# Keys and values before the output projection, and the next layer norm inside the gate chunks

**Profile.** One profiled execution on the slowest core, in us unless ns is written; L12 is line 12 of the kernel. 1 busy time (PEld: TensorE's weight loads), 2 busy tenths in 40 slices (PEclk: granted clock), 3 DMA queues, 4 the chain that ended last, 5 costly groups with the idle time before them and its releaser, 6 DMA issues.

```text
span 3942.5 us, 57861 instructions; the slowest of 8 cores (3903.3 to 3942.5 us)
## 1 busy us (share of the span) xinstructions
PE 3693.3 (94%) x17748; PEld 1617.8 (41%) x18104; DVE 1964.0 (50%) x2886; ACT 1672.9 (42%) x1859; POOL 1145.8 (29%) x1353
## 2 busy tenths in 40 slices
PE   3699999999999959999999899998999999999999
PEld 1333444444443324444444344443444444444444
DVE  4466666666666642222222225564555555555541
ACT  4598888888888831111221111212222121212220
POOL 0366666666666621211111111010101010110111
PEclk8899999999999979999999999999999999999999
DMA  9422322221011046888777855657575665747585
GB/s 222 104 33 35 63 41 63 42 61 38 12 38 33 17 149 169 229 245 227 208 204 224 229 160 166 173 185 159 184 210 162 200 180 173 198 154 177 155 235 155
DMA packets 328553, 563.23 MB, mean 143 GB/s; under 512 B 186816, under 2 KB 186816, under 8 KB 325696
## 3 DMA queue, kind: packets, MB, share of 16 engines
q0 software_dynamic: 90176, 332.97, 31.9%
q1 hardware_dynamic: 238080, 226.54, 20.8%
HBM read 480.78 MB, written 85.98 MB: 144 GB/s over the span
## 4 chain that ended last, share of the span: by engine, by line
PE 51%; DMA 4%; DVE 4%; SPq 2%; issue 1%; ACT 1%; DVEq 0%; ACTq 0%; POOLq 0%
PE psG L1188 17%; PE psU L1188 17%; PE psG L1208 6%; PE psU L1208 6%; PE psX L1240 4%; DMA xb<-x2s 2%; SPq L827 2%; DVE xb L1030 1%; DVE xb L1024 1%; PE psX L1257 1%; DVE bns L933 1%; DVE bns L934 1%; DMA wr<-wgu 1%; ACT xn L1127 0%; PE psX L1267 0%
## 5 line engine op out<-in xcount | busy, mean ns | idle before, releaser
L514 ACT ACTIVATE PT<-psL,negc 128x1024 bf16<-128x1024 f32 x745 | 805.9, 1113 | 98.6 <-PE psL L587 95.0
L1188 PE MATMUL psG<-lnT,wr 128*128 128x512 bf16 x3010 | 723.6, 380 | 55.4 <-DMA lnT<-xn 32.2
L1188 PE MATMUL psU<-lnT,wr 128*128 128x512 bf16 x3011 | 721.2, 380 | 3.2
L1048 DVE SCALAR_TENSOR_TENSOR hact<-psU,gb 128x512 bf16<-128x512 f32 x384 | 265.5, 691 | 812.7 <-ACT gb L1145 812.7
L1145 ACT ACTIVATE gb<-psG 128x512 bf16<-128x512 f32 x384 | 229.3, 597 | 1035.4 <-PE psU L1188 1035.3
L914 POOL DMA_DIRECT2D wr<-wgu x384 | 202.9, 528 | 1601.1 <-PE psU L1188 926.9
L587 PE MATMUL psL<-Q_all,K_fm 128*128 128x512 bf16 x1983 | 596.7, 380 | 27.0 <-ACT PT L514 13.4
L274 POOL TENSOR_TENSOR xa<-xa,PT 128x512 f32<-128x512 f32 x420 | 485.2, 1155 | 81.0 <-ACT PT L514 32.6
L1188 PEld LDWEIGHTS psG<-lnT,wr 128*128 128x128 bf16 x3072 | 300.2, 98 | 419.5 <-issue 61.8
L1188 PEld LDWEIGHTS psU<-lnT,wr 128*128 128x128 bf16 x3072 | 301.1, 98 | 364.0 <-issue 2.9
L602 PE MATMUL psO<-PT,Vt 128*128 128x512 bf16 x1447 | 434.4, 379 | 2.3
(11 more groups left out here) (164 smaller groups left out, 3983.6 us busy)
## 6 DMA issues: line engine op xcount, KB each, us to landing
wr<-wgu POOLq DMA_DIRECT2D x384, 512.0 KB, 4.2
wr<-wd POOLq DMA_DIRECT2D x192, 512.0 KB, 4.6
xa<-x SPq DMA_DIRECT2D x64, 512.0 KB, 7.0
xb<-x2s SPq DMA_DIRECT2D x64, 512.0 KB, 9.3
x1s<-xa SPq DMA_DIRECT2D x32, 512.0 KB, 3.4
xb<-x1s SPq DMA_DIRECT2D x32, 512.0 KB, 11.9
xr<-x1s SPq DMA_DIRECT2D x64, 256.0 KB, 9.5
x2s<-xr SPq DMA_DIRECT2D x64, 256.0 KB, 6.1
```

The costliest lines, as they stand in the source:

```text
L514: E.activation(PT[e % NPT][:, :], psL[e % 2][:, :], AF.Exp, bias=negc[b % 2][:, :], scale=1.0).then_inc(exp_ok, 1)
L1048: E.scalar_tensor_tensor(hact[:, hc * 512:(hc + 1) * 512], psU[k % 2][:, :], S127, gb[k % 2][:, :], ALU.mult, ALU.mult).then_inc(h_ok, 1)
L1188: i = E.matmul(ps[:, :], wr[m % NWR][:, o + c * 128:o + c * 128 + 128], lnT[:, c * 512:(c + 1) * 512], start=(c == 0), stop=(c == 7))
```

**Starting point.**

- time, median of 3 runs: 3940.68 us (3938.38 to 3946.45)
- the profiled execution's own time: 3944.12 us
- its span on the slowest core, core 0: 3942.5 us
- spans of cores 1 to 7: 3909.2, 3930.4, 3903.3, 3928.3, 3939.8, 3933.4, 3926.3 us
- mean granted clock of TensorE, cores 0 to 7: 0.977 to 0.986
- TensorE busy with matmuls: 3693.3 us, 94%
- VectorE busy: 1964.0 us, 50%
- ScalarE busy: 1672.9 us, 42%

**Task.**

```python
x = x + attention_a(ln(x))          # 8 query heads, one key and value head
x = x + ffn(ln(x))                  # silu(x Wg) * (x Wu), then Wd; int32 weights / 127
x = x + attention_b(ln(x))          # below
x = x + ffn(ln(x))                  # the same weights again

def attention_b(x):                 # quaternions: 256 of 4 numbers in a row
    keys = unit(x @ Wk.T + bk)
    values = x @ Wv.T + bv
    memory = cumsum(quat_mul(values, keys), axis=1)
    r = quat_mul(memory, conj(keys)) / sqrt(position)
    return x + (ln(r) * ln_g + ln_b) @ Wo.T + bo
```

**Change tried.** In the passes 7 to 14: TensorE and VectorE do `keyval` of the next block before `project` and `rest` of this one. ScalarE's root and normalising steps for the next block move from the end of the chunks into chunks 12 and 14 to 17, and their transposes ahead of those of `zT` in SyncE's queue, with the loads of x for the residual between them. The step `x * (1 + rstd) + bias` becomes a function of its own, `base`, done for four tiles before the residual of the first half. `norms`, `unit` and six of ten steps of `bound` come after `rest`, four of them after the residual of the second half. The waits follow the new order.

```diff
@@ -779,7 +779,7 @@
                     xb_at["B", i] = len(xb_at)
                 for p in range(NP):
                     one = norm_block(p)
-                    for use, s, b in ((p < 7, "B", p + 1), (mids(p), "r", p - 7), (one is not None, "1", one),
+                    for use, s, b in ((p < 7, "B", p + 1), (one is not None, "1", one), (mids(p), "r", p - 7),
                                       (mids(p), "2", p - 7)):
                         for i in range(4):
                             if use:
@@ -857,27 +857,27 @@
                             E.wait_ge(gu_ok, 24 * p + 24)
                             for i in range(4):
                                 turn("B", 4 * (p + 1) + i, lnT)
+                        if mids(p):
+                            b = p - 7
+                            for i in range(4):
+                                if fronts(p):
+                                    if i == 0:
+                                        E.wait_ge(kv_ps, 8 * (p - 6))
+                                    turn("1", 4 * (p - 6) + i, xnT)
+                                xload("e", 4 * b + i)
+                            if b:
+                                E.wait_ge(pj_ok, 4 * b)
+                            for i in range(4):
+                                turn("r", 4 * b + i, zT)
+                        for i in range(4):
+                            rstore(p, 0, i)
+                        for i in range(4):
+                            rload(p, 1, i)
                         if p == 5:
                             for i in range(4):
                                 xload("1", i)
                             for i in range(4):
                                 turn("1", i, xnT)
-                        if mids(p):
-                            b = p - 7
-                            if b:
-                                E.wait_ge(pj_ok, 4 * b)
-                            for i in range(4):
-                                turn("r", 4 * b + i, zT)
-                            for i in range(4):
-                                xload("e", 4 * b + i)
-                                if fronts(p):
-                                    if i == 0:
-                                        E.wait_ge(kv_ps, 8 * (p - 6))
-                                    turn("1", 4 * (p - 6) + i, xnT)
-                        for i in range(4):
-                            rstore(p, 0, i)
-                        for i in range(4):
-                            rload(p, 1, i)
                         if mids(p):
                             E.wait_ge(gu_ok, 24 * p + 24)
                             for i in range(4):
@@ -1017,12 +1017,15 @@
                         E.wait_ge(cu_ok, 2 * b + 1)
                         E.tensor_copy(carry_bf[0:1, :], carry[0:1, :]).then_inc(cu_ok, 1)
 
-                    def rest(t):
+                    def base(t):
                         xt = xbuf("e", t)
                         xl.wait(E, ("e", t))
                         E.wait_ge(r1p_ok, t // 4 + 1)
                         E.scalar_tensor_tensor(xt[:, :], xt[:, :], r1p[:, t:t + 1], bias[:, :],
                                                ALU.mult, ALU.add).then_inc(ts_ok, 1)
+
+                    def rest(t):
+                        xt = xbuf("e", t)
                         E.wait_ge(ts_ok, t + 1)
                         E.wait_ge(pj_ok, t + 1)
                         for ds in range(2):
@@ -1054,6 +1057,9 @@
                                     bound(b, i)
                                 if norm_block(p) and HM <= hc < HM + 4:
                                     xstats("1", 4 * norm_block(p) + hc - HM)
+                                if norm_block(p) and hc == HM + 6:
+                                    negmean("1", 4 * norm_block(p), 4, norm_block(p) + 1)
+                                    ones_plus(norm_block(p))
                                 if hc >= HM + 4:
                                     for i in range(3 * (hc - HM - 4), min(28, 3 * (hc - HM - 4) + 3)):
                                         retrieve(b, i)
@@ -1070,11 +1076,10 @@
                                           bass.AP(bcol, 0, [[8, 128], [1, 8], [0, 128]])).then_inc(bias_ok, 1)
                         if mids(p):
                             negmean("r", 4 * b, 4, b + 1)
-                        if norm_block(p):
-                            negmean("1", 4 * norm_block(p), 4, norm_block(p) + 1)
-                            ones_plus(norm_block(p))
                         if mids(p):
                             carry_on(b)
+                            for t in range(4 * b, 4 * b + 4):
+                                base(t)
                         for i in range(4):
                             residual(p, 0, i)
                         if p == 3:
@@ -1090,6 +1095,9 @@
                                 xstats("1", t)
                             negmean("1", 0, 4, 1)
                             ones_plus(0)
+                        if fronts(p):
+                            for t in range(4 * (p - 6), 4 * (p - 5)):
+                                keyval(t)
                         if mids(p):
                             for t in range(4 * b, 4 * b + 4):
                                 rest(t)
@@ -1097,14 +1105,15 @@
                                     negmean("2", t - 1, 1, t)
                             negmean("2", 4 * b + 3, 1, 4 * b + 4)
                         if fronts(p):
-                            for t in range(4 * (p - 6), 4 * (p - 5)):
-                                keyval(t)
                             norms(p - 6)
                             unit(p - 6)
-                            for i in range(NB0):
+                            for i in range(NB0 - 4):
                                 bound(p - 6, i)
                         for i in range(4):
                             residual(p, 1, i)
+                        if fronts(p):
+                            for i in range(NB0 - 4, NB0):
+                                bound(p - 6, i)
 
                 def scalar(E):
                     nl = 0
@@ -1149,6 +1158,14 @@
                                 E.wait_ge(mem_ps, t + 1)
                                 E.activation(vals[:, t % 4 * 1024:t % 4 * 1024 + 1024], psX[0][:, :], AF.Identity,
                                              bias=0.0, scale=rpos[:, t:t + 1]).then_inc(mem_ok, 1)
+                            if mids(p) and norm_block(p):
+                                f = norm_block(p)
+                                if hc == HM + 5:
+                                    root("1", 4 * f, 4)
+                                if HM + 7 <= hc < HM + 11:
+                                    t = 4 * f + hc - HM - 7
+                                    E.wait_ge(rstd_ok["1"], f + 1)
+                                    apply("1", t, xbuf("1", t)[:, :], f + 1)
                         if p < 7:
                             normal("B", 4 * (p + 1), p + 2)
                         if p == 3:
@@ -1161,8 +1178,8 @@
                             E.wait_ge(rstd_ok["r"], b + 1)
                             for t in range(4 * b, 4 * b + 4):
                                 apply("r", t, bb[:, t % 4 * 1024:t % 4 * 1024 + 1024], b + 1)
-                        if norm_block(p) is not None:
-                            normal("1", 4 * norm_block(p), norm_block(p) + 1)
+                        if p == 5:
+                            normal("1", 0, 1)
                         if mids(p):
                             for t in range(4 * b, 4 * b + 4):
                                 root("2", t, 1)
@@ -1219,6 +1236,8 @@
                         tl.wait(E, ("r", t))
                         if t % 4 >= 2:
                             E.wait_ge(x3_ok, t - 1)
+                        elif t // 4 < 7:
+                            E.wait_ge(kv_ok, 8 * (t // 4 + 2) - 1 + t % 4)
                         for ds in range(2):
                             h = slice(ds * 512, ds * 512 + 512)
                             for c in range(8):
@@ -1232,8 +1251,6 @@
                         for j, w in enumerate((Wk, Wv)):
                             if t % 4:
                                 E.wait_ge(kv_ok, 2 * t - 1 + j)
-                            elif t:
-                                E.wait_ge(x3_ok, t - 4 + 3 + j)
                             for ds in range(2):
                                 h = slice(ds * 512, ds * 512 + 512)
                                 for c in range(8):
@@ -1296,11 +1313,12 @@
                         if mids(p):
                             E.wait_ge(mem_ok, 4 * b + 4)
                             E.wait_ge(cu_ok, 2 * b + 2)
-                            for t in range(4 * b, 4 * b + 4):
-                                project(t)
                         if fronts(p):
                             for t in range(4 * (p - 6), 4 * (p - 5)):
                                 keyval(t)
```

(3 more changed lines are left out.)

**Effect.** Faster: a run takes 1.3% less time than it did.

The changed kernel takes 0.9866 of the time before, with a 95% interval of 0.9828 to 0.9904. On the 3941.47 us of the kernel before in the same comparison that is 3889 us (3874 to 3904), a gain of about 52 us. In many executions of both kernels one or both dies ran at a lower granted clock throughout; the ratio leaves them out and rests on two executions of the changed kernel (3881.2 and 3896.78 us), and as the profile of after is such an execution (spans 4041.9 to 4211.9 us, all-run median 4297.92 us), only stretches of it on cores at full clock are read.

A forecast was written before the change was run, and what follows sets the result against it. TensorE was taken as the bound in the last eight passes. Core 0: 3942 - 49 + 4, about 3897 us; core 5: 3940 - 38 + 4, about 3906; the slowest core sets the time, predicted 3904, range 3888 to 3926.

The forecast's parts named there:

- Where TensorE waits, and that the waits can go: Last eight passes, before projections, keys and values: nearly all 49 us of waits on core 0 go, some 38 on core 5.
- The base step as the price of an eviction: At the projections: VectorE's 1.28 us base step made each cost more than TensorE's 3.5 us; without it about 3.3 remain.
- x asked for earlier: Loads of x go behind transposes ready in gate chunk 17; in one seam TensorE had stood still 11.63 us before x arrived.
- The order, keys and values first: Between the halves of the down projection: keys and values, coming first, find both accumulators free and VectorE idle; no separate size.
- New stall for the residual of the second half: Second down projection: VectorE's 19.6 us of work against residuals wanted at 18; about half a microsecond at seven seams, 4 us.
- The late transposes of the last norm, the strongest way to slower: Next pass's first gate chunk waits some 7 us more per seam for late transposes: 3955 us; slower given 0.04.
- The sum: Whole kernel: core 0 about 3897 us, core 5 about 3906, the slowest core setting the time: 3904 us.

**Why the prediction was right, and where it was not.**

**The main cause.** TensorE was the bound in passes 7 to 14 and stood still between the two halves of the down projection, because VectorE was late with the accumulators. Two causes of that lateness were taken away: x, which VectorE's base step (`x * (1 + rstd) + bias`) needs, came late, and the base step itself stood between the evictions of neighbouring projections. With the norm of the next block inside the gate chunks (and with it its transposes and the loads of x early in SyncE's queue), but the base step still at each projection and projections first, seven passes took 1256.0 us against a mean of 1270.8 before: 14.8 us, the late loads of x. With the base step hoisted ahead of the first half's residuals as well they took 1230.8: 25.2 us more, VectorE's pace. Undoing the hoist in the changed kernel lost about 40 us, undoing the early norm 87; the hoist alone made the kernel 1.6% slower. So the early norm helps alone, the hoist helps only with it, and only together do they give the 52 us. Two smaller parts were not timed alone: the new places in SyncE's queue (they were kept with the norm late, and may have a share in those 87 us), and the split of the ten products into six and four.

**Where TensorE waits, and that the waits can go: right.** The forecast was that nearly all 49 us of core 0's waits and 38 of core 5's go. Core 5 had these waits before, 2300 us on:

```profile
PE psX L1225 <- DVE xb L1030: 15.7, 7, 4.9
PE psX L1240 <- DVE xb L1030: 11.9, 13, 1.1
PE psX L1240 <- DVE keys L989: 11.2, 7, 1.6
```

After, it had 0.5 us of waits from 2560 us on, and a pass with keys, values and projections took the 173.8 us of its matmuls.

**The base step as the price of an eviction: right.** The forecast was that the base step made a projection cost VectorE more than TensorE's 3.5 us, and that without it about 3.3 us remain. In the kernel before, evictions of neighbouring projections on core 5 are 4.7 us apart:

```profile
2700.26 1.41 DVE L1030 SCALAR_TENSOR_TENSOR xb<-psX,nmr,xb 128x512 f32<-128x512 f32 x2 [0.17 <-DVE xb L1024]
...
2704.97 1.41 DVE L1030 SCALAR_TENSOR_TENSOR xb<-psX,nmr,xb 128x512 f32<-128x512 f32 x2 [0.17 <-DVE xb L1024]
...
2709.68 1.41 DVE L1030 SCALAR_TENSOR_TENSOR xb<-psX,nmr,xb 128x512 f32<-128x512 f32 x2 [0.17 <-DVE xb L1024]
```

After, they are 3.45 us apart, TensorE's own pace, with 0.2 to 0.3 us of it VectorE's wait for TensorE. The base step took 1.28 us before and 1.27 after. The Trainium skill, in "VectorE: DVE Perf Modes", section "The TRN2 errata", gives (N+151)/0.96 ns for an fp32 `tensor_tensor`, 1.22 us for 1024 elements as an estimate; the bias additions here took 1.21 to 1.23, and the base step, which has two operations, a little more.

**x asked for earlier: right, and worth more than was thought.** The forecast named one seam, in which TensorE stood still for 11.63 us because x came late. The early x is a condition of the whole change: with the norm of the next block put back behind the gate chunks and the rest as changed, VectorE waited for x before all 28 base steps of core 5, 125.8 us in total, and the kernel was slower than before the change.

**The order, keys and values first: the step that failed.** The forecast let the new order share in the gain: keys and values, coming first, would find both accumulators free and VectorE idle. With the old order of projections, keys and values put back the kernel took 0.9856 of the time before, no more than with the new, and seven of eight cores had the same 1230.8 us for the seven passes. VectorE is as free after the projections, once its step is short enough. What the order buys is room for the projection's transposes (one core waited 5.0 us for them without it), and it costs VectorE's slack before the residual of the second half: the old order had no wait there, the new one two.

**New stall for the residual of the second half: right in kind, too large.** The forecast was 19.6 us of VectorE's work into 20.7 of matmuls that want their first residuals at 18, and half a microsecond at seven seams, 4 us. The half microsecond does not follow from these figures (19.6 less 18 is 1.6); it was nearer the measured value than its own working. Measured, on six cores that were at full clock in all seven passes: 0.5 us in two waits on five of them, 1.8 us in three waits on the sixth. That the slack is really gone is shown by the base step put back at each projection: about 3 us more work there became 22 to 27 us of waits at six or seven seams.

**The late transposes of the last norm, the strongest way to slower: did not happen.** The fear was 7 us more of waiting for them at the next pass's first gate chunk. No core of the changed kernel waited for them from 2410 us on, where five cores of the kernel before had one such wait each, 0.5 to 8.1 us. With the base step put back they did come late, on all eight cores, 2.4 to 12.6 us in all.

**The sum: 3904 us against 3889 measured, within the range of 3888 to 3926, but 1 us from its lower end.** The forecast's own terms give 3906 for the slower core, and not 3904. The term for the stall was 3.5 us too large, and one term was missing: the clock. On cores 0 and 5 the seven passes lost 56.5 and 45.7 us, against 49.2 and 38.8 us of waits; most of the 7 us is what TensorE loses after a long wait at the lower clock. The projections had a mean of 394 ns on core 0 and 388 on core 5 before, and 379 after, which on some 500 matmuls is 8 and 5 us. The mean span of a core fell by some 50 us, 3926.6 to 3876.3 in one execution; 40 of it lie in the seven passes and 3 behind them (151.9 to 148.6 us from the last projection to the end, with the old order kept), most of these the waits for the transposes of the last norm, 2.3 us in the mean. About 6 us lie ahead of the seven passes, where the executions of one kernel differ from core to core by more than 20; these were not traced to a cause.

**What to carry to other kernels.**

When an engine off the bound frees the bound's buffers, compare its time per buffer with the bound's time per buffer, and move out all that doesn't need the buffer; here 1.28 us of 4.7 decided. Before such a step is hoisted, look at when its own input is asked for: in a fixed order it blocks all that stands behind it, and hoisted while its loads still came late it made the kernel 61 us slower than it had been. And test the parts one at a time: the part that named the change could be taken out without loss.

**What the runs showed of the hardware.**

A long wait of TensorE costs more than its length. Two stretches of core 5, the first with the norm of the next block put back behind the gate chunks, the second with the old order of projections, keys and values put back (length, busy times, PEclk, DMA share, GB/s):

```profile
2700.00:2900.00 200.00, 180.46 (x820) 80.25 (x819) 109.95 (x174) 41.84 (x57) 19.00 (x36) 0.95 0.70 181
```

```profile
2500.00:3750.00 1250.00, 1249.76 (x5781) 563.06 (x5780) 731.31 (x1176) 298.75 (x410) 135.76 (x258) 1.00 0.67 187
```

With waits near 10 us the granted clock of 200 us was 0.95 in the mean, and in the kernel before single matmuls took up to 634 ns for 379, the lower level of 1.2 GHz; over 1250 us with 0.2 us of waits it was 1.00, 2.4 GHz. The 21 waits of up to 1.9 us in the run with the early norm alone left the mean matmul at 379 ns. The Trainium skill says in "TensorE: Matmul & The Clock Gate", section "What's actually happening", that a gate passes a part of the clock's pulses, by how busy the engine has been recently. The trace agrees: with the norm late, 16 matmuls took 6.19 us after a wait of 9.85 us, and the 16 after them 3.62.

The other surprise was the wait for x. In the kernel before, a load of 512 KB took a median of 9.3 us to land on core 0, but each stood in SyncE's queue behind a transpose. In pass 8 of core 0, SyncE's queue:

```profile
2684.18 8.22 SPq L827 DMA_TRANSPOSE xnT<-xn  x1
2692.49 0.53 SPq L822 DMA_DIRECT2D xb<-x2s  x1
2693.12 6.21 SPq L827 DMA_TRANSPOSE xnT<-xn  x1
2699.43 0.54 SPq L822 DMA_DIRECT2D xb<-x2s  x1
```

The first of ScalarE's normalising steps for these transposes began only at 2680.98 us, after 7.10 us of waiting for earlier transposes. With the norm late, in pass 8 of core 5, ScalarE was done with these steps at 2682.90 us, and the last load still went out only at 2695.09, behind a transpose of 7.76 us; the last of four loads was used 32.7 us after the first down projection of 20.7 us had begun (2707.46 against 2674.78).
